# Weight pieces of a grouped cross-attention kernel: two slots in turn for the split q and o weights, one piece per two score slots

**Profiler page.** The page is one execution under the profiler, slowest core; times in us unless marked ns, Lnnn a source line. Parts: engine busy times, 40 slices in busy tenths (PEclk is TensorE's granted clock), DMA queues, the critical chain, the costliest instruction groups (busy, mean ns, idle before and its releaser), DMA issues.

```text
span 521.0 us, 8810 instructions
## 1 busy us (share of the span) xinstructions
PE 470.3 (90%) x2245; PEld 216.3 (42%) x2245; DVE 419.4 (80%) x970; ACT 264.0 (51%) x562; POOL 251.3 (48%) x326
## 2 busy tenths in 40 slices
PE   4899999987899899989989998999999899966994
PEld 1355555543344344434434443443444344422451
DVE  5966664557788888888899888988888898898677
ACT  1344453355646654764575376458646654863210
POOL 6733332236453773566376446736553773555210
PEclk9999999988999999999999999999999999998898
DMA  8771020005566669576767757585666448545302
GB/s 273 290 249 75 0 81 0 2 1 117 125 138 127 137 111 179 102 159 113 148 118 142 163 101 152 110 161 116 146 142 120 81 90 171 102 81 101 66 17 82
DMA packets 148164, 61.07 MB, mean 117 GB/s; under 512 B 136816, under 2 KB 136944, under 8 KB 147504
## 3 DMA queue, kind: packets, MB, share of 16 engines
q1 hardware_dynamic: 148144, 60.84, 52.8%
HBM read 26.22 MB, written 1.05 MB: 52 GB/s over the span
## 4 chain that ended last, share of the span: by engine, by line
PE 46%; DVE 20%; POOL 14%; issue 14%; ACT 3%; POOLq 1%; DMA 1%; DVEq 1%; ACTq 0%; SPq 0%
PE o_proj L432 10%; POOL w_parts L1110 9%; PE scores L399 7%; DVE stage L918 6%; PE scores L297 6%; PE q_proj L386 6%; PE o_proj L297 4%; POOL stage L1165 4%; PE pv L297 3%; PE pv L415 3%; DVE ring L913 3%; DVE w_parts L746 2%; DVE acc L929 2%; PE q_turn L303 2%; PE q_proj L297 1%
## 5 line engine op out<-in xcount | busy, mean ns | idle before, releaser
L1165 POOL TENSOR_SCALAR stage<-ring,inv_total 128x512 f16<-128x512 f32 x128 | 88.5, 692 | 172.6 <-DVE inv_total L906 172.6
L652 ACT ACTIVATE ring<-ring,neg_max 128x512 f32<-128x512 f32 x128 | 92.3, 721 | 154.7 <-DVE neg_max L913 154.1
L918 DVE SCALAR_TENSOR_TENSOR stage<-ring,inv_total,stage 128x512 f16<-128x512 f32 x128 | 122.3, 956 | 4.2 <-POOL stage L1165 3.8
L913 DVE CUSTOM_DVE_ANT_0 ring<-scores,mask 128x512 f32<-128x512 f32 x128 | 88.0, 687 | 35.8 <-PE scores L399 33.1
L399 PE MATMUL scores<-kT,qT 128*128 (+1 forms) x384 | 104.2, 382 | 2.1 <-DVE normed L766 2.1
L432 PE MATMUL o_proj<-w_parts,attnT 128*128 128x512 f16 x384 | 93.3, 390 | 12.6 <-POOL w_parts L1110 6.6
L415 PE MATMUL pv<-ctx_mem,vals 128*128 128x512 f16 x384 | 93.0, 379 | 0.0
L386 PE MATMUL q_proj<-w_parts,xT 128*128 128x512 f16 x348 | 83.6, 382 | 10.3 <-POOL w_parts L1110 10.2
L1110 POOL TENSOR_TENSOR w_parts<-stage,w_parts 128x512 f16<-128x512 f32 (+1 forms) x68 | 85.4, 1266 | 0.6 <-issue 0.5
L432 PEld LDWEIGHTS o_proj<-w_parts,attnT 128*128 128x128 f16 x384 | 37.1, 100 | 64.0 <-POOL w_parts L1110 12.7
L415 PEld LDWEIGHTS pv<-ctx_mem,vals 128*128 (+1 forms) x384 | 37.6, 98 | 45.1
(11 more groups left out here) (93 smaller groups left out, 501.5 us busy)
## 6 DMA issues: line engine op xcount, KB each, us to landing
stage<-in_wo SPq DMA_DIRECT2D x28, 256.0 KB, 3.7
stage<-in_wq SPq DMA_DIRECT2D x24, 256.0 KB, 3.3
stage<-in_wk SPq DMA_DIRECT2D x8, 256.0 KB, 5.9
stage<-in_wq SPq DMA_DIRECT2D x2, 1024.0 KB, 8.5
ctx_mem<-stage SPq DMA_TRANSPOSE x128, 3.1
stage<-in_wv SPq DMA_DIRECT2D x4, 256.0 KB, 6.1
ring<-in_wv SPq DMA_DIRECT2D x4, 256.0 KB, 7.0
acc<-in_x SPq DMA_DIRECT2D x1, 1024.0 KB, 10.2
```

The lines of the kernel that those rows point to most:

```text
L652: nc.scalar.activation(ring[:, h], ring[:, h], ACT.Exp, bias=neg_max[:, h:h + 1], scale=-1.0, accum_out=total[:, h:h + 1]).then_inc(exp_re ...
L913: nc.vector.tensor_tensor_reduce(ring[:, h], S[h][:], mask[:, tt % QB], 1.0 / S_SCALE, BIG, ALU.add, ALU.min, neg_max[:, h:h + 1]).then_in ...
L918: nc.vector.scalar_tensor_tensor(probs[:, h, LO], ring[:, h], inv_total[:, h:h + 1], probs[:, h, HI], ALU.mult, ALU.subtract).then_inc(p_l ...
L1165: nc.gpsimd.tensor_scalar(probs[:, h, HI], ring[:, h], inv_total[:, h:h + 1], 1.0, ALU.mult, ALU.mult).then_inc(p_hi, 1)
```

**Starting point.**

- median of 3 runs: 521.21 us (518.89 to 521.45)
- profiled execution, its own time: 522.81 us
- its span: 521.0 us, mean granted TensorE clock 0.984
- busy: PE, DVE, ACT, POOL: 470.3, 419.4, 264.0, 251.3 us
- weight pieces in `w_low` L1110: 85.4 us of POOL in 64 pieces (the row counts 68 with their first forms)
- DMA: 61.07 MB, mean 117 GB/s

**Reference program.**

```python
def _L0_xattn_ref(hidden_states, cross_attention_states, attention_mask, ...):
    q = (hidden_states @ q_proj_w.T)       # 32 heads of 128
    k = (cross_attention_states @ k_proj_w.T)   # 8 heads, each used by 4 q heads
    v = (cross_attention_states @ v_proj_w.T)
    q, k = rmsnorm(q, q_norm_w), rmsnorm(k, k_norm_w)
    scores = einsum('bhqd,bhkd->bhqk', q, k) / sqrt(128) + attention_mask
    out = einsum('bhqk,bhkd->bhqd', softmax(scores), v)
    return out @ o_proj_w.T
x = x + _L0_xattn_ref(_layernorm(x), ctx_4096, ...)
# _L0_ffn_ref: dense = y @ weight.T + bias, kept where a row and a column
# belong to a cluster whose softmax of y @ centroids.T / 0.1 is over 0.01
x = x + _L0_ffn_ref(_layernorm(x), weight, bias, centroids, assignments)
```

**Modification.** There are now two slots of `w_parts` for q (4 and 0) and two for o (2 and 1). Groups take them in turn, so a matrix can be prepared while the one before is in use. One piece is prepared per two score slots, over the whole group: four pieces of the o matrix of the group at (0, 2), (1, 0), (1, 2), (2, 0), and four pieces of a coming q matrix at (2, 2), (3, 0), (3, 2) and, in the group after, (0, 0). ScalarE scales a piece before the exponential of its slot and casts it after that exponential; GpSimd subtracts after `p_high` (after `inv_rms` where h is 2). In group 0 the four pieces of the second q matrix go into slots (0, 0) to (0, 3). The matrix of the linear layer is appended to the q matrices as a ninth one, and `wf_*` semaphores, `WF_STAGE` and the special case of the last group are gone. Each of the four pieces has its own semaphore of loading, and the loads of the first matrices are four of 256 KB in place of one of 1 MB. The loop over groups 1 to 6 has a body of two groups and runs three times, on TensorE, ScalarE and GpSimd; on VectorE and SP it is as before.

```diff
-    Q_SCALED = {(0, 0): (0, 1), (0, 1): (2, 3)}
-    Q_HIGH = {(0, 2): (0, 1), (0, 3): (2, 3)}
-    Q_LOW = {(0, 2): (0,), (0, 3): (1, 2), (1, 0): (3,)}
-    O_SCALED = {(1, 0): (0, 1), (1, 1): (2, 3)}
-    O_HIGH = {(1, 3): (0, 1), (2, 0): (2, 3)}
-    O_LOW = {(1, 3): (0,), (2, 0): (1, 2), (2, 1): (3,)}
-    Q_LOAD = {(0, 2): 0, (0, 3): 1, (1, 0): 2, (1, 1): 3}
-    O_LOAD = {(2, 1): 0, (2, 2): 1, (2, 3): 2, (3, 0): 3}
+    Q_SPLIT = {(2, 2): 0, (3, 0): 1, (3, 2): 2, (0, 0): 3}
+    O_SPLIT = {(0, 2): 0, (1, 0): 1, (1, 2): 2, (2, 0): 3}
+    FIRST_Q_SPLIT = {(0, 0): 0, (0, 1): 1, (0, 2): 2, (0, 3): 3}
+
+    def q_piece(g, tt, h, first_group, last_group):
+        if first_group and tt == 0:
+            return g + 1, FIRST_Q_SPLIT[tt, h]
+        if (tt, h) not in Q_SPLIT or (last_group and tt > 0):
+            return None, None
+        return (g + 1 if tt == 0 else g + 2), Q_SPLIT[tt, h]
...
-        wk_sl, wv_sl, WQ = (0, 2), (1, 3), 4
-        WF, WO, LAST_WO = 0, 1, 2
+        wk_sl, wv_sl = (0, 2), (1, 3)
+        q_slot, o_slot = (4, 0), (2, 1)
+        WF = q_slot[G % 2]
...
@@ TensorE @@
-                    if new_weights is not None:
-                        pe.wait_ge(wq_lo, new_weights + c + 1)
+                    if tt == 0:
+                        pe.wait_ge(wq_lo, C * q + c + 1)
...
-            with pe.Fori(1, G - 1) as g:
-                group(g)
+            with pe.Fori(0, (G - 2) // 2) as pair:
+                group(2 * pair + 1, 1)
+                group(2 * pair + 2, 0)
...
@@ ScalarE, in each slot @@
+                        q, k = q_piece(g, tt, h, first_group, last_group)
+                        if q is not None and not (first_group and tt == 0):
+                            act.wait_ge(wq_loaded[k], 16 * q + 16)
+                            w_scale(WQ_STAGE, k, wq_scaled)
+                        if (tt, h) in O_SPLIT:
+                            act.wait_ge(wo_loaded[O_SPLIT[tt, h]], 16 * g + 16)
+                            w_scale(WO_STAGE, O_SPLIT[tt, h], wo_scaled)
...
+                            w_high(q_slot[(parity + 1) % 2 if tt == 0 else parity], WQ_STAGE, k, wq_hi, wq_scaled,
+                                   C * q + k + 1)
...
@@ GpSimd, in each slot @@
+                        q, k = q_piece(g, tt, h, first_group, last_group)
+                        if q is not None:
+                            w_low(q_slot[(parity + 1) % 2 if tt == 0 else parity], WQ_STAGE, k, wq_hi, C * q + k + 1, wq_lo)
+                        if (tt, h) in O_SPLIT:
+                            k = O_SPLIT[tt, h]
+                            w_low(o_slot[parity], WO_STAGE, k, wo_hi, R * g + k + 1, wo_lo)
...
@@ SP, after the transpose of the slot @@
+                        if q is not None and not last_group and not (last_load and tt > 0):
+                            load_q_piece(q + 1, k)
+                        if not last_group and (tt, h) in O_SPLIT:
+                            load_o_piece(g + 1, O_SPLIT[tt, h])
```

More of the change, by code:

```diff
@@ L167, in build @@
         x_loaded, mask_loaded = sem("x_loaded"), sem("mask_loaded")
-        wq_loaded, wo_loaded, wf_loaded = sem("wq_loaded"), sem("wo_loaded"), sem("wf_loaded")
+        wq_loaded = [sem(f"wq_loaded{k}") for k in range(C)]
+        wo_loaded = [sem(f"wo_loaded{k}") for k in range(R)]
         norm_w_loaded, ffn_loaded, out_stored = sem("norm_w_loaded"), sem("ffn_loaded"), sem("out_stored")
@@ L431, in o_proj, with group @@
                     for n, (a, s) in enumerate(PASSES):
-                        last = nc.tensor.matmul(OP[:], attnT[:, a, h * P:(h + 1) * P], w_parts[:, slot, s, h],
+                        last = nc.tensor.matmul(OP[:], attnT[:, a, h * P:(h + 1) * P], w_parts[:, o_slot[parity], s, h],
                                                 start=(h == 0 and n == 0), stop=(h == R - 1 and n == 2))
                 last.then_inc(o_proj_done, 1)
-            def group(g, first_group=False, last_group=False):
+            def group(g, parity, first_group=False, last_group=False):
                 for tt in range(TT):
@@ L463, in group @@
                         if h == 1 and has_v:
-                            q_proj(v, (tt + 3) % TT, C * g + C if tt == 1 else None)
+                            q_proj(v, (tt + 3) % TT, g + 1 if tt else g, (parity + 1) % 2 if tt else parity)
                         if h == 2 and past(u, 2):
-                            o_proj(u - 2, *prev2)
+                            o_proj(u - 2, *prev2, parity if tt >= 2 else (parity + 1) % 2)
                         if h == 3 and past(u, 1):
@@ L521, in _ @@
             y_turn(2)
-            o_proj(UNITS - 1, G - 1, TT - 1)
+            o_proj(UNITS - 1, G - 1, TT - 1, (G - 1) % 2)
             logits(2)
@@ L591, in x_part @@
                                      bank[:].rearrange("p (c k) -> p c k", c=C), ACT.Copy).then_inc(xT_hi, 1)
-            act.wait_ge(wq_loaded, 16)
+            for k in range(C):
+                act.wait_ge(wq_loaded[k], 16)
             with act.Fori(1, LN_TILES) as t:
@@ L692, in group @@
+                        if (tt, h) in O_SPLIT:
+                            k = O_SPLIT[tt, h]
                             if first_group:
+                                act.wait_ge(k_proj_done, NK)
+                            elif tt == 0 and parity == 1:
                                 act.wait_ge(v_proj_done, NK)
[L694 to L724, removed]
+                            if not first_group and past(g, 2):
+                                act.wait_ge(o_proj_done, TT * g - TT + 1)
+                            w_high(o_slot[parity], WO_STAGE, k, wo_hi, wo_scaled, R * g + k + 1)
+            group(0, 0, first_group=True)
+            with act.Fori(0, (G - 2) // 2) as pair:
+                group(2 * pair + 1, 1)
+                group(2 * pair + 2, 0)
@@ L726, in logit_exponentials @@
+            group(G - 1, (G - 1) % 2, last_group=True)
             def logit_exponentials(tt):
@@ L1185, in group @@
                             inv_rms((tt + 1) % 2, q_ss, q_eps, q_rms, v)
[L1187 to L1191, removed]
-                        for k in O_LOW.get((tt, h), ()):
-                            if last_group:
-                                w_low(WF, WF_STAGE, k, wf_hi, k + 1, wf_lo)
-                            else:
-                                w_low(WO, WO_STAGE, k, wo_hi, R * g + k + 1, wo_lo)
-            group(0, first_group=True)
-            with pool.Fori(1, G - 1) as g:
-                group(g)
-            group(G - 1, last_group=True)
+                        q, k = q_piece(g, tt, h, first_group, last_group)
+                        if q is not None:
+                            w_low(q_slot[(parity + 1) % 2 if tt == 0 else parity], WQ_STAGE, k, wq_hi, C * q + k + 1, wq_lo)
+                        if (tt, h) in O_SPLIT:
+                            k = O_SPLIT[tt, h]
+                            w_low(o_slot[parity], WO_STAGE, k, wo_hi, R * g + k + 1, wo_lo)
+            group(0, 0, first_group=True)
+            with pool.Fori(0, (G - 2) // 2) as pair:
+                group(2 * pair + 1, 1)
+                group(2 * pair + 2, 0)
+            group(G - 1, (G - 1) % 2, last_group=True)
             inv_std(1)
```

82 lines of the change are left out of this document (39 added, 43 removed).

**Forecast.** PE, busy 90% of the span, was taken as the bound, stalled by weight waits. Stalls of 22.5 us, minus 2 for DVE, plus 1 in the last group, gave 21.5 us off: 500 us, likeliest 496 to 505, range 494 to 511.

**Effect.** Faster: a run takes 4.6% less time than it did.

The changed kernel takes 497.01 us (median of 4, 495.42 to 498.21) against 521.14 us before (median of 4, 518.89 to 521.45). The ratio is 0.9544, 95% interval 0.9506 to 0.9582. The profiled execution took 497.14 us, its span is 495.3 us, 25.7 us less than the span before.

What follows compares the result with a forecast made beforehand.

Steps and rivals of the forecast that it cites:

- q stalls, o stalls, loop: PE's waits for weights in q_proj (13.4 us) and o_proj (8.9), plus three fewer loop turns (0.2), go: 22.5 us.
- What it costs on DVE: Two pieces in every unit collide with DVE work; 0.08 us charged in each of 24 units, 2 us.
- the comparison of 1.35 us with 1.44: Per unit, the pieces' summed DVE cost of 1.35 us just fits the 1.44 us free on DVE.
- 0.55 for the piece at h=0: p_low starts inside the w_low after h=0 and ends late by 0.55 us, bounds 0 and 0.9.
- the shared budget of 0.8 at h=2: p_low's wait at h=3 and DVE's idle time before mask_max together take 0.8 us, bounds 0.25 and 1.0.
- Last group: Five pieces in place of eight; the idle stretch before o_proj hides most of DVE's gain: 1 us, possibly 4.
- ScalarE, SP, loads, loop body: Costs on scales and casts, load order, four 256 KB loads and the longer loop body, taken as nothing.
- B: Rival: DVE and GpSimd become the bound, pieces cost nearer 1.9 us per unit, 10 us given back: 510; chance 0.2.
- C: Rival: p_low of h=2 is held 0.97 us behind w_low, delaying q_norm and q_turn: about 525; chance 0.06 in full.
- its partial form: The h=2 collision delays q_norm at half the units only: 511 us; chance 0.06.
- D: Rival: stalls stay as ScalarE, a load or the o piece is late; the q part alone goes: 508; chance 0.06.

Runs made afterwards that it cites:

- extra_h3: Changed kernel plus one more w_low-sized GpSimd subtraction after p_high of h=3 in every unit of groups 1 to 6: 517.5 us, 0.9889 of the kernel before.
- extra_h1: Changed kernel plus one more w_low-sized GpSimd subtraction after p_high of h=1 in every unit of groups 1 to 6: 498.61 us, 0.9563 of the kernel before.
- no_low: Changed kernel with the low part of every weight piece in the 8 groups computed on 4 of 512 columns only: 496.57 us, 0.9524 of the kernel before.
- h2_only: Changed kernel with low parts of the h=0 pieces in groups 1 to 7 cut to 4 of 512 columns, h=2 pieces whole: 516.08 us, 0.9877 of before.
- o_alone: Changed kernel with the q matrix back to one slot and its old places, o as changed: 526.65 us, 1.012 of the kernel before.
- q_alone: Changed kernel with the o matrix back to one slot and its old places, q as changed: 507.67 us, 0.9739 of the kernel before.
- rotated: Changed kernel with o prepared one group ahead and q earlier, leaving the last group one piece: 497.57 us, 0.9534 of the kernel before.

**Why the prediction was right, and which terms were off.**

The forecast was 500 us (likeliest 496 to 505), measured 497.0. The time, the sign and the main mechanism held; three terms of the sum were mis-sized, and one effect came in that no term had.

- *q stalls, o stalls, loop: 22.5 us.* From slot (3, 0) of group 0 to the last group they came to 21.17 us in all, where 6 x (2.23 + 1.27) + 0.2 = 21.2 were forecast. This step held to 0.1 us. Only the o stall of group 0 was smaller, 0.96 for 1.27.
- *What it costs on DVE: 2 us charged, 0 measured.* The step that failed is the comparison of 1.35 us with 1.44. The single prices were near: 0.55 for the piece at h=0 was 0.50, and the shared budget of 0.8 at h=2 was 0.49 of idle time and 0.25 of waiting, 0.74. But this budget is shared with DVE's idle time, which was already counted in the 1.44 us that are free. Only the 0.25 is a cost. So the pieces take 0.75 us per unit and not 1.35, and two thirds of a microsecond stay free by that sum. What can be used of it is less, nearer the 0.49 us before mask_max: extra_h3 puts 1.13 us more on VectorE's chain (0.88 in p_low, 0.25 of waiting), and the unit grows by 0.74, so 0.4 us were absorbed. With a piece more at h=1 or all subtractions cut short (extra_h1, no_low) the unit is 10.81 us.
- *Last group: 1 us forecast, 2.0 in the profile.* The shorter waits for attnT are 1.64 us of it, the rest lies in where the slow stretch fell. The size isn't settled: the second profile of the same kernel spends 2.51 us more there, all of it at the lower clock.
- *Group 0: the clock.* 1.47 us that no step of the prediction had, and that come and go between runs of the same order of work. Without them the span would be some 24 us shorter than before; the interval of the ratio says 22 to 26. The 3 us between the forecast and the measured median are mostly the 2 us charged for DVE and not spent.
- *ScalarE, SP, loads, loop body: nothing.* PE is never idle from 178 to 412 us, so none of them reached it.

The rivals: B (the two engines become the bound) fell; the margin it lived on was my double counting. C did not happen in this kernel, since 0.49 us of idle time is left where 1.0 would be needed; but h2_only and o_alone show that its mechanism and its place are real, its price (0.95 us for 0.97) and its threshold (p_low is held from 0.99 us of idle time on and free up to 0.93) nearly as forecast. Its share of the units was not: three of four in h2_only, so 516 us and not the 511 of its partial form. In o_alone it is one unit in four, and most of the loss there are the q stalls. D fell, as q_alone shows what it would have looked like.

The Trainium skill (SBUF — State Buffer, Who interferes with whom) says that whichever of the two engines comes first gets the shared pair of ports for its whole instruction, and the other is blocked. The runs agree on the order: in h2_only 0.15 us of phase decides which of the two pays. On the amount the rows are a little lower than a full block: a held p_low ends 0.55 us after the piece and not its own 0.74, and the piece held at 310.22 ends 1.01 us after p_low and not 1.15. (That the rows agree to 0.01 us, as the prediction has it, holds of its two collisions with each other.) For inv_rms the measurement kept deciding against the rule: in extra_h3 it ran from 310.70 to 311.71, and the p_low begun at 310.77 took 0.74 us.

**What to carry to other kernels.**

Measure a pipeline's loss by the distance between the same instruction of successive units, find the one unit without a stall, and take that as the floor; waits alone showed 16.8 us of what was 22. Preparing weights evenly, with a second slot, pays in full only when all streams that share the engine are spread, and which one is spread first matters: q spread with o in a burst won 14 us, o spread with q still in a burst was 5 us slower than both in bursts. Where two engines lock each other out, the price of an operation is set by its place, not its length, and idle time in front of a tie is a risk and not a reserve.

**What the runs showed of the hardware.**

- Two instructions on VectorE and GpSimd that start within 0.01 us of each other: GpSimd's went first and VectorE's took 1.72 us in place of 0.74. With VectorE 0.14 us ahead, GpSimd's took 1.61 in place of 1.15 (h2_only).
- GpSimd's small power operation (128x4, 1.01 us) did not hold a VectorE instruction with two operands in SBUF that started 0.07 us after it (extra_h3).
- In group 0 PE is idle for 2.1 and then for 2.7 us, and behind these waits twelve matmuls take 3.4 to 4.4 us in place of 2.75: at the first place (from 112.7 us) in some profiles, at the second (from 124 us) in others, at both in before and no_low. In the last group the granted clock fell from 1.00 to 0.50 after PE had waited 3.2 us, in the second profile of the changed kernel for longer than in the first, and stayed at 1.00 after a wait of 1.9 us (rotated, no_low). The same kernel's profiles differ by 2.5 us there, so a difference of 2 us between two single profiles can be just this.
